# Moving the first node matmul, its bias and the node base of a graph-network block into edge layer 2

### Which function is being tuned?

```python
h = relu(layernorm(x))
deg = segment_sum(ones, src);  dis = where(deg > 0, deg ** -0.5, 0)
w = where(src == dst, 0, dis[src] * edge_weight * dis[dst])
x = x + segment_sum(w[:, None] * h[dst], src) + (dis * dis)[:, None] * h
h = relu(layernorm(x))
filt = silu(edge_attr @ We1 + be1) @ We2 + be2            # 50 -> 128 -> 128
agg = segment_sum(h[src] * filt, dst)
out = x + h + silu(agg @ Wn1 + bn1) @ Wn2 + bn2           # x + GNN(h), whose own residual is h
```

### What was edited?

In edge layer 2 the sum over duplicates is formed transposed (fold), copied to SBUF by ScalarE, and multiplied with Wn1 (project) before it is scattered, so m_table collects agg @ Wn1; it starts from bn1 in place of zero (the clearing stores of edge layer 1 send bn1). The same layer loads each group of z_table once more in order, computes relu(layernorm) and x of it, and stores their sum, the node base, in base_table. The last stage loads the sums and the base, GpSimd adds bn2 to the base, and each pair is transposed, passed through SiLU straight out of PSUM, multiplied with Wn2 and added to the base. Eight groups of the base are loaded at the end of edge layer 2. The detour rows of duplicates are now two per partition.

```diff
 edge_layer(2), SyncE, per group:
+                            if not isinstance(g, int) or g >= 2:
+                                store_base(g - 2, i - 1, b, K, P)
+                            sp.dma_start(zn[0:n, b, 0:tiles, :], node_rows(z_table[0:N, :], g, tiles)).then_inc(node_in[b], 16)
...
 VectorE:
+                    def node_stats(g, i, b, tiles, n):
+                        dve.wait_ge(node_in[b], i * 16 + 16)
+                        nc.vector.tensor_copy(r_now[0:n, b, 0:tiles], r_all[0:n, bass.ds(g * K, tiles)])
+                        for j in range(tiles):
+                            last = nc.vector.bn_stats(st_n[0:n, j, :], zn[0:n, b, j, 0:D])
+                        steps.link(last)
...
+                    def node_base(g, b, tiles, n):
+                        dve.wait_ge(node_normed, g + 1)
+                        for j in range(tiles):
+                            last = nc.vector.scalar_tensor_tensor(
+                                out=base[0:n, b, j, :], in0=zn[0:n, b, j, 0:D], scalar=r_now[0:n, b, j:j + 1],
+                                in1=base[0:n, b, j, :], op0=ALU.mult, op1=ALU.add)
+                        last.then_inc(base_made, 1)
...
                             if mlp and nxt and k == 2:
                                 norm(g + 1, i + b, 1 - b, nxt, nxt_n)
+                            if mlp and k == 0:
+                                node_stats(g, i, b, tiles, n)
+                            if mlp and k == 1:
+                                node_coefficients(g, b, tiles, n)
+                            if mlp and k == 4:
+                                node_base(g, b, tiles, n)
...
 ScalarE:
+                            if mlp:
+                                copy_fold(p, b, k, pair, n)
                             if mlp and (to := pair_ahead(g, i, b, k, 2)):
                                 hide(*to)
...
                             if mlp and k == 3 and size(g + 1)[0]:
                                 norm(g + 1, 1 - b, *size(g + 1))
+                            if mlp and tiles == K and k in (2, 3):
+                                node_norm(g, i, b, range((k - 2) * PAIRS, (k - 1) * PAIRS), n, k == 3)
...
 TensorE:
+                    def fold(p, b, k, pair, n):
...
+                        if len(pair) == 2:
+                            nc.tensor.matmul(bank_[:, 0:2 * P], data[1], same_[:, P:3 * P],
+                                             start=True, stop=False, skip_group_check=True)
+                            last = nc.tensor.matmul(bank_[:, 0:P], data[0], same_[:, 0:P],
+                                                    start=False, stop=True, skip_group_check=True)
...
+                    def project(p, b, k, pair, n):
+                        pe.wait_ge(fold_copied, p + 3)
+                        pe.wait_ge(sums_ready, p + 1)
+                        for m in range(len(pair)):
+                            last = nc.tensor.matmul(pair_sums[(b + k) % 2][0:n, m * D:(m + 1) * D],
+                                                    sums_t[:, (b + k) % 2, m * n:(m + 1) * n], w1n[:, :],
+                                                    start=True, stop=True)
+                        last.then_inc(summed, 1)
...
                             if mlp:
+                                fold(p, b, k, pair, n)
                                 if to := pair_ahead(g, i, b, k, 2):
                                     hide(*to)
                                 if to := pair_ahead(g, i, b, k, 1):
                                     make_filter(*to)
-                                pe.wait_ge(message_ready, p + 3)
...
+                                project(p, b, k, pair, n)
+                                continue
...
 last stage:
+                for g in range(RING):
+                    load_sums(g)
...
+                for g in range(NG + 1):
+                    tiles, n = size(g)
+                    b = g % RING
+                    sp.wait_ge(out_ready, g + 1)
+                    sp.dma_start(node_rows(out, g, tiles), bs[0:n, b, 0:tiles, :]).then_inc(rows_out[b], 16)
+                    if g + RING <= NG:
+                        load_sums(g + RING)
+                    if g >= LAG and g - LAG + RING <= NG:
+                        load_base(g - LAG + RING)
...
-                nodes_2.pool_program(pool, None, norm, 2)
+                    nc.gpsimd.tensor_tensor(here, here, b2n_rows[0:n, :].unsqueeze(1).to_broadcast([n, tiles, D]),
+                                            ALU.add).then_inc(based, 1)
...
-                    nc.tensor.matmul(hidden_p[(b + k) % 2][:, 0:len(js) * n], w1n[:, :],
-                                     mt[:, (b + k) % 2, 0:len(js) * n],
-                                     start=True, stop=True).then_inc(hid_summed, 1)
...
-                        nc.tensor.matmul(bank_[0:n, 0:len(js) * D], first_rows[:, 0:n], b2n_terms[:, 0:len(js) * D],
-                                         start=True, stop=False, skip_group_check=True)
```

More of the change, by code:

```diff
@@ L590, in groups @@
                 def groups(eng, group, per_turn=None):
-                    with eng.Fori(0, NG // 2 - 1) as i:
+                    first = 1 if mlp else 0
+                    for g in range(2 * first):
+                        group(g, g // 2, g % 2, K, P)
+                    with eng.Fori(first, NG // 2 - 1) as i:
                         if per_turn is not None:
-                            steps.enter(i, per_turn)
+                            steps.enter(i, per_turn, first)
                         for b in range(2):
@@ L735, in pick_rows @@
                         mine, many, way = key[0:n, b, 0:tiles], dup[0:n, 0:tiles], detour[0:n, 0:tiles]
-                        steps.link(nc.vector.tensor_scalar(way, mine, -1.0, spare_row[0:n, :], ALU.mult, ALU.add))
+                        steps.link(nc.vector.scalar_tensor_tensor(out=way, in0=mine, scalar=-1.0,
+                                                                  in1=spare_row[0:n, 0:tiles], op0=ALU.mult, op1=ALU.add))
                         steps.link(nc.vector.scalar_tensor_tensor(out=way, in0=many, scalar=1.0, in1=way,
@@ L791, in _ @@
                         norm(0, 0, 0, K, P)
[L792 to L797, removed]
+                    groups(dve, group, 2 * (3 + (2 + 2 * ln_steps if mlp else 0)))
                 @block.scalar
@@ L824, in hide, with copy_fold, node_norm @@
                                              bias=b1e[:, 0:1]).then_inc(hid_ready, 1)
+                    def copy_fold(p, b, k, pair, n):
+                        cols = len(pair) * n
+                        act.wait_ge(folded, p + (PAIRS + 2))
+                        act.wait_ge(summed, p + PAIRS)
+                        nc.scalar.activation(sums_t[:, (b + k) % 2, 0:cols], fold_p[(b + k) % 2][:, 0:cols],
+                                             ACT.Copy).then_inc(fold_copied, 1)
+                    def node_norm(g, i, b, js, n, last_of_all):
+                        act.wait_ge(coef_n_ready, g + 1)
+                        if not isinstance(g, int) or g >= 2:
+                            act.wait_ge(base_stored[b], i * 16)
+                        for j in js:
+                            last = nc.scalar.activation(
+                                base[0:n, b, j, :], zn[0:n, b, j, 0:D], ACT.Relu,
+                                scale=coef_n[0:n, b, 0, j:j + 1], bias=coef_n[0:n, b, 1, j:j + 1])
+                        if last_of_all:
+                            last.then_inc(node_normed, 1)
                     def group(g, i, b, tiles, n):
@@ L838, in group @@
                                 norm(g + 1, 1 - b, *size(g + 1))
+                            if mlp and tiles == K and k in (2, 3):
+                                node_norm(g, i, b, range((k - 2) * PAIRS, (k - 1) * PAIRS), n, k == 3)
+                        if mlp and tiles == 1:
+                            node_norm(g, i, b, range(1), n, True)
                     if mlp:
@@ L877, in make_filter @@
                         last.then_inc(filter_ready, 1)
+                    def fold(p, b, k, pair, n):
+                        bank_, same_ = fold_p[(b + k) % 2], same[0:n, b, k, :]
+                        data = [message[0:n, (b + k) % 2, m, :] for m in range(len(pair))]
+                        pe.wait_ge(message_ready, p + 3)
+                        pe.wait_ge(compared, p + (PAIRS + 2))
+                        pe.wait_ge(fold_copied, p + 1)
+                        if len(pair) == 2:
[3 more added lines that the diff above has]
+                                                    start=False, stop=True, skip_group_check=True)
+                        else:
+                            last = nc.tensor.matmul(bank_[:, 0:n], data[0], same_[:, 0:n], start=True, stop=True)
+                        last.then_inc(folded, 1)
+                    def project(p, b, k, pair, n):
[6 more added lines that the diff above has]
```

(63 more changed lines are left out.)

200 lines of the change are left out of this document (74 added, 126 removed).

### Where does the old version spend its time?

How to read it: one execution, slowest core, us unless ns; L and a number is a source line. 1 busy time by engine, 2 the same in 40 slices (tenths; PEclk the granted TensorE clock), 3 DMA queues, 4 the chain that set the end, 5 groups by cost and what they waited for, 6 DMA issues and landing times. The chain is left out here.

```text
span 3241.6 us, 36615 instructions
## 1 busy us (share of the span) xinstructions
PE 1292.9 (40%) x5867; PEld 1005.3 (31%) x5867; DVE 1434.2 (44%) x6645; ACT 888.2 (27%) x2208; POOL 2412.7 (74%) x2658
## 2 busy tenths in 40 slices
PE   5300222222222222222144545353645454554899
PEld 3200122222222222222123434242433343333777
DVE  9999412121212121212134444444444343436888
ACT  7677100000000000000012212122222222224999
POOL 2255688888888888888758888888888888865786
PEclk9755555555555555555555655556556555556999
DMA  2199544444444444444334444444444444445885
GB/s 78 34 395 387 165 83 80 83 80 83 80 83 82 82 82 81 83 81 83 39 70 66 72 65 72 66 71 67 71 67 68 69 70 68 68 111 155 275 284 190
DMA packets 270215, 347.69 MB, mean 107 GB/s; under 512 B 41332, under 2 KB 227672, under 8 KB 270168
## 3 DMA queue, kind: packets, MB, share of 16 engines
q0 software_dynamic: 137600, 104.17, 24.6%
q1 hardware_dynamic: 132568, 243.06, 23.5%
HBM read 191.72 MB, written 155.34 MB: 107 GB/s over the span
## 5 line engine op out<-in xcount | busy, mean ns | idle before, releaser
L683 POOL DMA_INDIRECT m_table<-sums,sums_at x391 | 629.7, 1610 | 151.5 <-issue 114.6
L683 POOL DMA_INDIRECT z_table<-sums,sums_at x391 | 633.3, 1620 | 141.2 <-issue 113.4
L833 ACT ACTIVATE sums<-pair_sums 128x256 f32<-128x256 f32 x392 | 149.7, 382 | 2052.9 <-PE pair_sums L899 1976.8
L895 PE MATMUL pair_sums<-got,same 128*128 128x128 f32 x392 | 154.6, 498 | 1151.1 <-DMA got<-g_table,gather_at 890.9
L657 POOL DMA_INDIRECT got<-z_table,gather_at x391 | 405.3, 1037 | 130.4 <-issue 110.6
L657 POOL DMA_INDIRECT got<-g_table,gather_at x391 | 389.0, 995 | 119.1 <-issue 119.1
L895 PEld LDWEIGHTS pair_sums<-got,same 128*128 128x128 f32 x392 | 98.3, 311 | 1207.2 <-issue 1127.0
L702 DVE COPY gather_at<-dst_i 128x10 int32 (+2 forms) x40 | 7.2, 183 | 900.1 <-DMA got<-g_table,gather_at 895.1
L895 PE MATMUL pair_sums<-message,same 128*128 128x128 f32 x392 | 120.3, 406 | 634.2 <-DVE message L758 634.2
L726 DVE SCALAR_TENSOR_TENSOR junk<-spread,key,before 128x128 bf16<-128x128 int32 (+2 forms) x782 | 321.2, 411 | 0.0
L895 PEld LDWEIGHTS pair_sums<-message,same 128*128 128x128 f32 x392 | 95.6, 300 | 642.9 <-issue 599.4
(11 more groups left out here) (155 smaller groups left out, 3367.2 us busy)
## 6 DMA issues: line engine op xcount, KB each, us to landing
z_table<-zt SPq DMA_DIRECT2D x39, 660.0 KB, 8.6
rows_n<-z_table SPq DMA_DIRECT2D x39, 660.0 KB, 8.3
rows_n<-in_x SPq DMA_DIRECT2D x39, 640.0 KB, 6.6
g_table<-gt SPq DMA_DIRECT2D x39, 640.0 KB, 7.2
spread<-in_src_by_tile SPq DMA_DIRECT2D x195, 128.0 KB
m_table<-zeros SPq DMA_DIRECT2D x195, 128.0 KB
spread<-in_dst_by_tile SPq DMA_DIRECT2D x195, 128.0 KB
mn<-m_table SPq DMA_DIRECT2D x39, 640.0 KB, 6.6
```

Source lines behind the costliest of these rows:

```text
L683: pool.indirect_dma_start(sums_table[:, :], bass.IndirectOffsetOnAxis(sums_at[0:n, b, j:j + 1], axis=0), sums[0:n, b, j, :], None, compute ...
L833: nc.scalar.activation(sums[0:n, b, pair[0]:pair[-1] + 1, 0:D], pair_sums[(b + k) % 2][0:n, 0:len(pair) * D].rearrange("p (j d) -> p j d", ...
L895: last = nc.tensor.matmul(bank_[0:n, 0:D], same_[:, 0:n], data[0], start=True, stop=(len(pair) == 1))
```

### How long did it take before?

| what | value |
|---|---|
| time, median of 3 runs | 3233.76 us (3229.79 to 3235.11) |
| span of the profiled execution (no other time is given for it) | 3241.6 us |
| busy, share of the span: PE, PEld | 40%, 31% |
| busy: DVE, ACT, POOL | 44%, 27%, 74% |
| edge layer 1, about | 330 to 1565 us |
| edge layer 2, about | 1565 to 2953 us |
| last stage, about | 2960 to 3242 us |
| mean transfer rate over the span | 107 GB/s |

### Faster or slower?

New time over old: 1.0032, so close to no change.

The changed kernel takes 3242.98 us (median of ten runs, 3238.6 to 3244.74) against 3233.61 us before; the ratio is 1.0032, with a 95% interval of 1.0024 to 1.0040. It is slower by 0.3%. Behind this small number two large ones cancel.

What follows compares the result with a forecast made beforehand. GpSimd's issuing was taken to bound layer 2, VectorE's chain just over it after the change, and transfers the last stage afterwards. 3234 + 47 - 71 = 3210 us, range 3150 to 3275; faster 0.62, within 0.2% 0.08, slower 0.30.

Steps and rivals of the forecast that it cites:

- layer 2 losing 47 us: Edge layer 2: the added work and transfers cost 1.2 us for each of 39 groups, 47 us lost.
- the last stage winning 71: Last stage: without a matmul, bias matmul, copy, normalisation and GpSimd's coefficients, it falls from 281 to near 210 us.
- The way to the other side: Layer 2: VectorE's chain or bulk transfers cost 3 us per group, 117 us lost, time 3280 us; slower had chance 0.30.
- The starting point: Edge layer 2 before the change: GpSimd's issuing of indirect transfers binds it, 33.0 us per group of ten tiles.
- The price of the bulk transfers: Layer 2: a load and a store of 0.65 MB per group cost roughly 1.1 us.
- VectorE's chain: Layer 2: added VectorE work and waits for ScalarE give about 33.5 us per group, just over GpSimd's 33.0.
- this clock: Layer 2: TensorE's halved clock could make VectorE's chain cost 3 us per group, in the 3280 us case.
- The two costs overlap rather than add: Layer 2: the longer VectorE chain and the bulk transfers together cost 1.2 us per group.
- its binding: Last stage: before, 281 us with TensorE and ScalarE 91% busy; afterwards transfers bind it.
- The rate of transfers: Last stage: 72 MB at 326 to 385 GB/s take 186 to 220 us, plus about 12 at the ends.

### Why was the prediction wrong?

The prediction was 3210 us, faster, with layer 2 losing 47 us and the last stage winning 71. Measured against a second profile of the kernel before, layer 2 with its tail lost 120 us (108.0 + 11.6) and the last stage won 104. Both signs were right, both sizes too small, and the loss more so. **The main cause of the slower time is that a group in layer 2 got about 3 us longer (35.8 us in place of 32.7), held there by two bounds of nearly one length, either of which is enough:** the scatters that wait behind bulk transfers, and VectorE's lengthened chain. With only the store and the load cut into pieces of 128 KB that SyncE issues pair by pair, layer 2 took 1352 us, with only the chain shortened (ScalarE's node rows put ahead of its edge rows) 1353, and with both, nothing left out, 1233 us in place of 1350; the kernel then took 3126 us.

That the time still lies within the stated range of 3150 to 3275 us is luck: an error of 73 us in layer 2 met one of 33 us the other way in the last stage. The way to the other side that the prediction named, 3 us per group or 117 us lost, had layer 2 right (120 us).

- **The starting point was right.** GpSimd's issuing bounded layer 2 at 33.0 us per group. In the kernel with both costs taken away it does so again: 364 scatters and as many gathers in 1180 us (1670 to 2850 us), 32.4 us per ten tiles.
- **The price of the bulk transfers failed.** The prediction scaled a single wait of 4.69 us, seen beside eight loads, down to 1.1 us for two transfers. But a scatter does not wait in proportion to the bytes of a burst: with whole transfers and the chain shortened, a pair waited about 3 us in place of 0.30 in each group (3.26 in one of them), by the profile for the scatters issued under the two transfers to land, and layer 2 took 1322 us against 1233 with the same bytes in 128 KB pieces behind landed scatters: 89 us, or 2.3 us for each of 39 groups. The Trainium skill, "DMA: Bandwidth & Descriptors", section "Issuing engines are not separate DMA queues", says that transfers issued by different engines run on the same 16 DMA engines and interleave; the trace agrees so far that SyncE's store and load held up GpSimd's scatters by those 3 us. An estimate by the Trainium skill, the same page, section "Anatomy of one DMA", whose fit for transfers issued by GpSimd has the bytes over 436 GB/s as its variable part, gives 3.05 us for the 1.33 MB of a store and a load; the wait beyond the usual 0.30 us was 2.96 us. The same estimate would give 12.4 us for the eight loads, beside which 4.69 us were seen, so the agreement for two is no rule. The rule of the Trainium skill, the same page, section "Measured", to batch transfers to 1 MiB or more is one for reaching 75% of the peak rate, and these runs show a case in which smaller transfers were faster.
- **VectorE's chain was seen, and sized too low.** The prediction had 33.5 us per group. With the bulk transfers gone and the chain as it was, groups followed one another at 34.3 and 37.4 us in turn, 35.9 us on the mean, and layer 2 still took 1349 us. The prediction had no term for the difference between the two: VectorE's turn of its loop, 2.9 us idle every second group. With four groups in the loop in place of two and the transfers left out, the time fell by 24 us; the nine turns saved, at 2.9 us, make 26. With ScalarE's node rows ahead of the edge rows and the transfers left out, layer 2 took 1263 us, 86 us less, 2.2 us per group. VectorE also waited 148 us in that layer for filters from TensorE, whose granted clock there was 0.55, near its lower level of 1.2 GHz; the prediction named this clock as a danger, and what it costs no run shows.
- **"The two costs overlap rather than add" was right, and it is why the change was hard to mend.** Taking out the transfers alone gave 3242 us, shortening the chain alone 3247, cutting the transfers alone 3244. The waits moved from one cause to the other: with pieces alone GpSimd's waits for landed scatters fell from 104.7 to 5.9 us, and its waits for sums rose from 33.9 to 100.9. Only both together gave the 117 us.
- **A third part was not foreseen, and its cause stays open.** Kernels in which SyncE issues keys, edge attributes and transfers pair by pair took about 30 us less in layer 2 than those in which it issues a group's keys together and the attributes behind them (with the chain shortened: 1233 us with pieces against 1263 with no transfers at all, and 1322 against 1353 with whole ones). These pairs also differ in the pacing and the lag of the transfers.
- **The last stage: its binding was misread, its end was right.** The prediction took TensorE and ScalarE, 91% busy, for its bound. With the first matmul and the copy taken out of it alone, the stage took 287 us against 291. The chain of waits of its middle holds no matmul: it runs through the loads of z rows into buffers that VectorE frees (two thirds of the chain in one profile, 41.5% in another) and through the work on those rows. So the gain came first from the node base: with it moved and the first matmul back in place the stage took 233 us, TensorE busy throughout its middle. Moving the matmul too then took it to 188 us. Apart, the matmul gave 4 us; behind the base it gave 45 us.
- **The rate of transfers was too low.** The prediction put 186 to 220 us and 12 us of ends on 326 to 385 GB/s, scaled up from stretches that did not fill the queues. The stage ran at 392 GB/s over its whole length and at 419 in its middle, and took 187 us from the last scatter on, in place of 210. The gain was 33 us larger (104 against 71): 23 of them are this rate, and 10 come from the stage before, which the prediction counted as 281 us and which is 291 from the last scatter on in the second profile.

### What carries over to other kernels?

When a stage is full at one engine, price the work moved into it against every resource there, and expect several bounds at once: if taking one cost out gives nothing, look where the waits moved before calling that cost harmless. Bulk transfers beside small transfers that something waits for are worth cutting and issuing just behind a landing; here 128 KB pieces removed 87 us that whole ones cost. A busy share of 91% is no proof of a bound: the chain of waits of that stretch says whether the busy engine is in it.

### What did the runs show of the hardware that was not expected?

VectorE's loop of two groups turned back at a cost of about 0.4 us each in the kernel before (6.6 us of idle time in 34 groups, so 17 turns) and of about 3 us after (48.7 us in 16 turns), when its body had grown by the node work. With the node base's arithmetic left out it was 0.4 us again (5.7 us in 16). The first instruction of a turn after, and the same one in the next group, which follows without a turn:

```profile
2223.14 0.23 DVE L727 COPY gather_at<-src_i 128x10 int32 x1 [3.07 <-issue]
...
2257.49 0.17 DVE L727 COPY gather_at<-src_i 128x10 int32 x1
```

The queue that brings instructions went from 37 to 115 packets; without that arithmetic it held 31. The Trainium skill, "Runtime: NRT & Kernel Launch", section "Instruction fetch mechanics", says that a taken branch whose target lies outside the small window of loaded instructions has to fetch it first; the trace agrees in kind, and with half the turns the queue held 96 packets. In the kernel with both costs removed the turns still idle VectorE (46.2 us in 16), but GpSimd is the bound there.

A wait that the profile put down to ScalarE's sums was probably at times one for landed scatters: with whole transfers and the chain shortened, 16 waits of about 3 us were named so, at the very place behind the transfers where 19 others were named after the scatters.
